# Both rotary products in one VectorE instruction, and a new order of the calls on all engines, in a fused attention and feed-forward kernel

## What was changed

The two rotary products become one instruction over 2 x 512 columns. It doesn't swap halves while reading; the sine table is stored rotated by half a head instead, and `join` on GpSimd swaps the halves of `t2` as it reads. The lists of calls of all engines are ordered anew; most of the new order is the old one counted from another starting point, and some calls change places. The shared banks are given out anew.

```diff
 BANK = {"Q": (0, 2,),
         "K": (0, 1,),
-        "PT": (0, 2,),
-        "V": (1, 3,),
+        "PT": (3, 0,),
+        "V": (1, 2,),
...
-        sq, t1, t2 = sb("sq", [P, 2, HD]), sb("t1", [P, 2, 2, HD]), sb("t2", [P, 2, HD])
+        sq, t12 = sb("sq", [P, 2, HD]), sb("t12", [P, 3, 2, HD])
+        t1, t2 = t12[:, 0:2], t12[:, 2]
...
             def join(n, g):
...
-                v = t1[:, n % 2, g, :]
-                nc.gpsimd.tensor_tensor(v, v, t2[:, g, :], ALU.add).then_inc(joined.sem, 1)
+                v = t1[:, n % 2, g, :].rearrange("p (h s d) -> p h s d", h=H, s=2)
+                turned = t2[:, g, :].rearrange("p (h s d) -> p h s d", h=H, s=2)[:, :, ::-1, :]
+                nc.gpsimd.tensor_tensor(v, v, turned, ALU.add).then_inc(joined.sem, 1)
...
             def rope(n, c):
...
-                tab = rot[:, n // NT % 2, :, n % NT, g, :]
-                bank, heads = pj[c % 2], H // 2
-                nc.vector.tensor_tensor(t1[:, n % 2, g, h:h + 512].rearrange("p (h d) -> p h d", h=heads),
-                                               bank[:].rearrange("p (h d) -> p h d", h=heads),
-                                               tab[:, 0].unsqueeze(1).to_broadcast([P, heads, D]), ALU.mult)
-                turned_product(nc.vector, n, g, h, bank[:]).then_inc(roped.sem, 1)
+                bank, heads = pj[c % 2], 512 // D
+                both = [P, 2, heads, D]
+                nc.vector.tensor_tensor(t12[:, n % 2:3:2 - n % 2, g, h:h + 512].rearrange("p k (h d) -> p k h d", h=heads),
+                                        bank[:].rearrange("p (h d) -> p h d", h=heads).unsqueeze(1).to_broadcast(both),
+                                        rot[:, n // NT % 2, :, n % NT, g, :].unsqueeze(2).to_broadcast(both),
+                                        ALU.mult).then_inc(roped.sem, 1)
...
 # VectorE
             for s in SLOTS:
...
+                norms(s + 1, 6)
+                norms(s + 1, 7)
                 input_low(s + 2)
-                norms(s + 1, 7)
                 norms(s + 1, 8)
+                residual(s - 1)
                 sums(s)
-                residual(s - 1)
                 rope(s + 2, 0)
                 reciprocals(s)
                 centre(s - 1)
                 rope(s + 2, 1)
                 rope(s + 2, 2)
+                causal_add(s - 1)
                 variances(s - 1)
                 causal_max(s + 2)
+                causal_bias(s + 2)
                 rope(s + 2, 3)
+                standardise(s - 1)
+                affine(s - 1)
+                sums_of_squares(s + 2)
+                maxima(s + 1)
+                gated_values(s - 1, 0)
+                subtract(s + 1)
+                gated_values(s - 1, 1)
+                norms(s + 2, 0)
+                gated_values(s - 1, 2)
+                norms(s + 2, 1)
+                causal_reciprocal(s + 2)
+                norms(s + 2, 2)
+                causal_normalise(s + 2)
+                norms(s + 2, 3)
+                norms(s + 2, 4)
+                norms(s + 2, 5)
+                layer_output(s - 1)
...
 # TensorE
             for s in SLOTS:
...
-                transpose_p(s - 3, 0)
-                scores(s - 2, 2)
                 transpose_p(s - 3, 1)
+                transpose_p(s - 3, 0)
                 hidden(s - 4, "GATE")
                 scores(s - 2, 3)
+                hidden(s - 4, "VALUE")
                 values(s - 3, 0)
-                hidden(s - 4, "VALUE")
                 values(s - 3, 1)
+                values_in(s - 2, 0)
                 values(s - 3, 2)
-                values_in(s - 2, 0)
                 values(s - 3, 3)
                 ffn_out(s - 4)
                 attend(s - 3, 0)
                 attend(s - 3, 1)
+                causal_project(s)
                 project(s, 0)
+                causal_transpose(s - 1)
                 values_in(s - 2, 1)
-                causal_project(s)
+                causal_out(s - 3)
                 project(s, 1)
+                transpose_qk(s - 1, 0, 0)
                 mean(s - 3)
-                transpose_qk(s - 1, 0, 0)
-                causal_transpose(s - 1)
+                transpose_qk(s - 1, 0, 1)
+                project(s, 2)
...
 # tables()
-    tab = np.stack([cos[:, None, :] * both, (sin * sign)[:, None, :] * both], 0)
+    tab = np.stack([cos[:, None, :] * both, np.roll((sin * sign)[:, None, :] * both, D // 2, 2)], 0)
```

More of the change, by code:

```diff
@@ L57 @@
 CAUSAL = STEPS - 1
-DRAIN = 7
+DRAIN = 6
 SLOTS = range(-5, STEPS + DRAIN)
@@ L90 @@
         "U": (0, 3,),
-        "A_QKV": (2,),
+        "A_QKV": (3,),
         "A_SCORES": (3,),
-        "A_PT": (3,),
-        "A_MIX": (2,),
-        "A_OUT": (0,),
+        "A_PT": (0,),
+        "A_MIX": (0,),
+        "A_OUT": (2,),
         "MEAN": (1,),
         "VAR": (2,),
-        "SPREAD": (1,),
+        "SPREAD": (2,),
         "ATTN": (1,)}
@@ L102 @@
 for s in SLOTS:
[L103 to L108, removed]
+    JOBS += [("VAR", s - 4, 0),
              ("A_MIX", s - 2, 0),
              ("SPREAD", s - 4, 0),
+             ("PT", s - 3, 1),
              ("PT", s - 3, 0),
-             ("PT", s - 3, 1),
              ("GATE", s - 4, 0),
+             ("VALUE", s - 4, 0),
              ("U", s - 3, 0),
              ("U", s - 3, 1),
-             ("VALUE", s - 4, 0),
              ("V", s - 2, 0),
@@ L119 @@
              ("ATTN", s - 3, 0),
+             ("A_QKV", s, 0),
+             ("A_PT", s - 1, 0),
              ("V", s - 2, 1),
-             ("A_QKV", s, 0),
+             ("A_OUT", s - 3, 0),
+             ("Q", s - 1, 0),
              ("MEAN", s - 3, 0),
-             ("Q", s - 1, 0),
-             ("A_PT", s - 1, 0)]
+             ("Q", s - 1, 1),
+             ("A_SCORES", s, 0),
+             ("K", s - 1, 0),
+             ("K", s - 1, 1)]
 JOBS = [job for job in JOBS if (causal if job[0].startswith("A_") else valid)(job[1])]
@@ L319, in input_of @@
             return xs[:, n // NT % 2]
[L321 to L327, removed]
         block = ctx.enter_context(nc.Block())
@@ L432, in _ @@
             for s in SLOTS:
+                load_pieces(s + 4, 1)
+                duplicate_values(s + 3, 1)
+                load_pieces(s + 4, 2)
                 load_pieces(s + 4, 3)
+                duplicate_values(s + 3, 0)
                 load_pieces(s + 5, 0)
[L435 to L438, removed]
             for t in range(NT):
@@ L733, in _ @@
             for s in SLOTS:
[L734 to L749, removed]
                 square(s, 2)
-                causal_pT(s - 1)
                 keys(s - 1, 0)
@@ L756, in _ @@
                 causal_exp(s)
-                next_weights_high(s - 1)
                 probabilities_out(s - 2, 0)
@@ L761, in _ @@
                 gelu(s - 3, 1)
-                first_weights_high(s, 3)
+                gelu(s - 3, 2)
+                warm_exp(s)
+                values_copy(s - 1, 0)
+                values_out(s - 2, 0)
+                values_out(s - 2, 1)
+                input_high(s + 1)
+                exponentials(s - 1)
+                next_weights_high(s)
+                causal_qkv(s + 1)
+                first_weights_high(s + 1, 1)
+                causal_pT(s)
+                first_weights_high(s + 1, 2)
+                square(s + 1, 0)
+                values_copy(s - 1, 1)
+                square(s + 1, 1)
+                queries(s, 0)
+                centred_squares(s - 2)
+                first_weights_high(s + 1, 3)
+                queries(s, 1)
             nc.scalar.activation(warm[:, STEPS + 2:STEPS + 3], warm[:, 0:1], ACT.Silu)
@@ L1327, in _ @@
             for s in SLOTS:
[L1328 to L1333, removed]
                 variance(s - 4)
-                causal_scores(s - 1)
+                scores_open(s - 2)
                 causal_mix(s - 2)
-                scores_open(s - 2)
                 scores(s - 2, 0)
                 scores(s - 2, 1)
+                scores(s - 2, 2)
                 spread(s - 4)
+                transpose_p(s - 3, 1)
                 transpose_p(s - 3, 0)
-                scores(s - 2, 2)
-                transpose_p(s - 3, 1)
                 hidden(s - 4, "GATE")
                 scores(s - 2, 3)
+                hidden(s - 4, "VALUE")
                 values(s - 3, 0)
-                hidden(s - 4, "VALUE")
                 values(s - 3, 1)
+                values_in(s - 2, 0)
                 values(s - 3, 2)
-                values_in(s - 2, 0)
                 values(s - 3, 3)
@@ L1354, in _ @@
                 attend(s - 3, 1)
+                causal_project(s)
                 project(s, 0)
+                causal_transpose(s - 1)
                 values_in(s - 2, 1)
-                causal_project(s)
+                causal_out(s - 3)
                 project(s, 1)
+                transpose_qk(s - 1, 0, 0)
                 mean(s - 3)
-                transpose_qk(s - 1, 0, 0)
-                causal_transpose(s - 1)
```

(8 more changed lines are left out.)

## What the kernel has to compute

```python
def attn_layer(x, Wqkv, qs, ksc, Wo):            # x: 512 x 128 of one sequence
    q, k, v = split_heads(x @ Wqkv)              # 16 heads of 64 each
    q = l2norm(q) * qs
    k = l2norm(k) * ksc
    q = q * cos * scale + rotate_half(q) * sin * scale
    k = k * cos / scale + rotate_half(k) * sin / scale
    return local_attention(q, k, v) @ Wo         # windows of 32, this one and the one before
def ffn_layer(x, g, bln, W1, b1, W2, b2):
    xn = layernorm(x) * g + bln
    a, gate = split(xn @ W1 + b1)
    return a * gelu(gate) @ W2 + b2
xn = layernorm(x)
y = xn
for i in range(6):
    y = attn_layer(shift_tokens(y)) + y
    y = ffn_layer(shift_tokens(y)) + y
out = x + causal_attention(xn) * silu(y)
```

## The kernel as it stood

| | |
|---|---|
| time, median of 2 runs | 469.95 us (468.49 to 471.4) |
| profiled execution, its own time | 468.74 us |
| its span on the slowest core (core 3) | 466.9 us |
| spans of the 8 cores | 461.0 to 466.9 us |
| busy TensorE products / weight loads | 429.8 us (92%) / 353.5 us (76%) |
| busy VectorE | 387.1 us (83%) |
| busy ScalarE | 340.5 us (73%) |
| busy GpSimd | 321.2 us (69%) |
| share of TensorE in the chain that ended last | 88% |

### Profiler output for the unedited kernel

The page is one execution under the profiler, slowest core; times in us unless marked ns, Lnnn a source line. Parts: engine busy times, 40 slices in busy tenths (PEclk is TensorE's granted clock), DMA queues, the critical chain, the costliest instruction groups (busy, mean ns, idle before and its releaser), DMA issues.

```text
span 466.9 us, 19540 instructions; the slowest of 8 cores (461.0 to 466.9 us)
## 1 busy us (share of the span) xinstructions
PE 429.8 (92%) x8230; PEld 353.5 (76%) x8230; DVE 387.1 (83%) x859; ACT 340.5 (73%) x607; POOL 321.2 (69%) x204
## 2 busy tenths in 40 slices
PE   4455999999999999999999999999999999999982
PEld 4244788788888878888878888878888888887772
DVE  2578779988999998998988998989999899894434
ACT  2333667877878888788787787887888877877654
POOL 3787776876886796696696697688679659554200
PEclk9997989999999999999999999999999999999999
DMA  5623142253143154134154224224223312311200
GB/s 124 163 80 100 42 116 69 62 137 93 50 126 89 53 126 107 45 95 125 46 97 115 70 63 126 65 76 117 82 60 92 80 46 54 82 37 37 69 2 25
DMA packets 32327, 37.84 MB, mean 81 GB/s; under 512 B 5232, under 2 KB 23024, under 8 KB 32240
## 3 DMA queue, kind: packets, MB, share of 16 engines
q1 hardware_dynamic: 32240, 36.58, 30.4%
HBM read 18.21 MB, written 0.26 MB: 40 GB/s over the span
## 4 chain that ended last, share of the span: by engine, by line
PE 88%; DVE 4%; ACT 3%; issue 2%; DMA 2%; SPq 1%; POOL 1%; ACTq 0%; POOLq 0%; DVEq 0%
PE ring L1080 46%; PE pj L1080 16%; PE sc L1080 10%; PE ring L1113 9%; PE ring L1153 5%; DMA qsc_sb<-qsc_dram 2%; PE ring L1229 1%; DVE norm_v L823 1%; SPq L340 1%; ACT sq L576 1%; DVE t L325 0%; POOL w_lo L474 0%; DVE norm_v L833 0%; DVE t L811 0%; ACT L765 0%
## 5 line engine op out<-in xcount | busy, mean ns | idle before, releaser
L506 POOL TENSOR_TENSOR t<-t,norm_r 128x1024 f32<-128x1024 f32 x48 | 90.4, 1904 | 90.8 <-DVE norm_r L794 90.8
L496 POOL TENSOR_TENSOR t<-t 128x1024 f32<-128x1024 f32 x48 | 112.6, 2367 | 3.5 <-DVE t L325 3.3
L576 ACT ACTIVATE sq<-pj 128x512 f32<-128x512 f32 x96 | 57.5, 598 | 37.5 <-PE pj L1080 34.1
L811 DVE TENSOR_TENSOR t<-pj,rot 128x512 f32<-128x512 f32 x96 | 66.1, 688 | 21.2 <-ACT sq L576 19.6
L325 DVE TENSOR_TENSOR t<-pj,rot 128x512 f32<-128x512 f32 x96 | 65.3, 680 | 0.0
L1080 PEld LDWEIGHTS ring<-pT,v 64*64 64x64 f32 x2304 | 51.8, 134 | 16.8 <-issue 14.3
L1080 PE MATMUL pj<-w_hi,xs_hi 128*128 128x512 f32 x96 | 46.5, 484 | 17.3 <-DVE xs_lo L953 13.6
L1080 PE MATMUL ring<-pT,v 64*64 64x32 f32 x2304 | 60.1, 222 | 1.0 <-issue 0.9
L823 DVE TENSOR_REDUCE norm_v<-sq 128x32 f32<-128x2048 f32 x24 | 54.6, 2275 | 0.0
L516 POOL TENSOR_TENSOR pn<-e,den 128x1024 f32<-128x1024 f32 x24 | 45.7, 1906 | 12.8 <-DVE den L887 12.8
L1080 PE MATMUL ring<-values_sb,wo_sb 128*128 128x128 f32 x384 | 50.8, 287 | 1.3 <-ACT values_sb L625 1.3
(11 more groups left out here) (119 smaller groups left out, 955.8 us busy)
## 6 DMA issues: line engine op xcount, KB each, us to landing
v<-v_sb SPq DMA_DIRECT2D x96, 128.0 KB, 2.4
wst<-wqkv_dram SPq DMA_DIRECT2D x66, 128.0 KB, 2.8
v<-v_sb SPq DMA_DIRECT2D x84, 64.0 KB, 2.0
wo_sb<-wo_dram SPq DMA_DIRECT2D x24, 128.0 KB, 3.0
wf_sb<-wf_dram SPq DMA_DIRECT2D x18, 134.5 KB, 2.5
wf_sb<-wf_dram SPq DMA_DIRECT2D x6, 134.0 KB, 3.1
qsc_sb<-qsc_dram SPq DMA_DIRECT2D x6, 128.0 KB, 4.9
v<-wqkv_dram SPq DMA_DIRECT2D x6, 128.0 KB, 4.5
```

The source lines that it names most:

```text
L496: nc.gpsimd.tensor_tensor(v, v, t2[:, g, :], ALU.add).then_inc(joined.sem, 1)
L506: nc.gpsimd.tensor_tensor(v, v, norm_r[:, n % NORMS, g * H:g * H + H].unsqueeze(2).to_broadcast([P, H, D]), ALU.mult).then_inc(normed.sem, 1)
L576: nc.scalar.activation(sq[:, c // 2, h:h + 512], pj[c % 2][:], ACT.Square).then_inc(squared.sem, 1)
L811: nc.vector.tensor_tensor(t1[:, n % 2, g, h:h + 512].rearrange("p (h d) -> p h d", h=heads), bank[:].rearrange("p (h d) -> p h d", h=heads ...
```

## Forecast, written ahead of the run

The prediction took TensorE to bound the steady part, about 404 of 470 us. It took off 3.5 us for the order and perhaps half a microsecond for table loads: 470 - 4 = 466 us, from 460 to 473.

## On the chip

Run time went up by 5.4%.

The changed kernel takes 497.99 us (median of 11 runs, 495.05 to 504.14), the kernel before 472.94 us beside it (10 runs). The ratio is 1.0542, with a 95% interval of 1.0487 to 1.0597: 5.4% slower, where 1% faster was forecast. The ratio is that of undisturbed runs, and the profiled execution took 506.1 us, longer than any timed one, so its spans overstate the loss.

A forecast was written before the change was run, and what follows sets the result against it.

The forecast's parts named there:

- The step that failed: Whole kernel: the new order of calls takes 3.5 us off; the only new wait seen was for the gated values.
- 16.82 us for each tile: TensorE between two first projections: work nearly throughout, for each of 24 tiles, so about 404 of the 470 us.
- The merged rotary product: VectorE: one product at 1.21 us replaces two of 0.69 and 0.68 us; its saved time counts for nothing more.
- GpSimd's swapped read: GpSimd's sum: even if slower it is hidden, since GpSimd idled 86.2 us waiting for the norms.
- The saving on VectorE: Merged rotary product on VectorE: saves at most 0.16 us each, so 0.6 us a tile.
- The strongest way to the slower side: Feed-forward's second product waits for VectorE's subtraction: 0.3 us on each of 24 tiles, 7 us, ending near 473 us.
- The gain from the order: TensorE's mean behind four Q transposes, residual ahead of the sum of exponentials: half of 7.3 us counted, 3.5 us off.
- The row behind the term: Profile row: the weight load of the mean on TensorE waited for the residual 21 times, 7.3 us in all.
- The norms that were put into VectorE's wait for the layer output: VectorE: norms 4 and 5 move ahead of the layer output, into a wait of 12.4 us in 24 times.
- The half microsecond for fewer table loads of ScalarE: The drain at the kernel's end: fewer table loads of ScalarE may give back half a microsecond.

## Afterwards

### Why the prediction was wrong

**The main cause** is a late DMA copy. TensorE's weighting by the values reads copies of a step's values that SyncE issues in two halves. In the old list of SyncE the first half of a step's copies stood ahead of the second. In the new list each slot issues the second half, then pieces of weights, and only then the first half. The copies land after TensorE has come to the products that read them. With that one call moved ahead, and all the rest of the change kept, the kernel took 467.99 us instead of 497.99 (ratio to the kernel before 0.9881 instead of 1.0542). With SyncE's new list alone in the old kernel it took 531.72 us (ratio 1.1252, 1.1107 to 1.1397).

**The step that failed** is what the forecast made of the new order. It took TensorE's 16.82 us for each tile as given, counted the waits that the order removes (3.5 us), and on the other side saw one new wait, for the gated values. New waits for DMAs were put at nothing, with no row and no reason. That most of the new order is the old one counted from another starting point doesn't hold for SyncE. In a slot of the kernel before, the last issue of the copies ended at 218.80 us and TensorE began to read them at 224.22, 5.4 us later and without a wait. In a slot of the changed kernel the last issue ended at 165.54, 0.75 us before TensorE was ready; that copy landed 5.1 us after the start of its issue, at about 170.06, and TensorE's products started at 170.10, after a wait of 3.81 us. The other term that the forecast put at nothing is the clock: it fell behind such waits.

**The size.** The loss has two parts, and in that slot they can be read off. It is 24.54 us long, where the old kernel had 16.82, so 7.7 us are lost. 3.81 us are the wait. The products between the wait and the next projection take 10.03 us at a granted clock of 0.50 to 0.54; with the early copy the same stretch takes 6.1 us (122.03 to 128.13) at 1.00. That makes 3.9 us. Over the kernel, on the slowest core of the profiled execution: TensorE's waits ahead of products into the shared banks without a named releaser, nearly all in front of the weighting by the values, are 21.3 us from 50 to 450 us. The clock lost (1 - 0.946) x 504.2 = 27.2 us of full-speed time, where the old kernel lost (1 - 0.987) x 466.9 = 6.1. Together, 42 us, they more than cover the 37.3 us by which the spans differ (the timed medians differ by 25 us). So, as an estimate, about half of the loss is the wait and half the clock.

Not every wait lowered the clock. Behind five of them (3.45, 2.06, 3.81, 2.59 and 1.58 us) it was 0.50 to 0.66 over the next 5 us; behind one of 1.78 us, and behind all those of 1.24 us or less, it stayed at 1.00. By the clock in windows of 5 us, these five waits, 13.5 us in all, were followed by some 20 us of lost full-speed time. That the idle time lowered the clock is shown by the changed kernel with ten extra products on TensorE in each step, just before it waits for the copies, and SyncE's list unchanged: the clock was 1.00 in every 50 us window from 50 to 450 us (the kernel took 515.37 us, with 55.7 us of work added). The Trainium skill, page "TensorE: Matmul & The Clock Gate", section "HAM oscillation — how this bites in real kernels", describes a kernel whose TensorE waits for a DMA in each step and restarts each time at the lower clock. The trace agrees for the five waits: 0.50 from 170 to 175 us, behind a wait of 3.81 us.

**The merged rotary product** was forecast at 1.21 us against 0.69 and 0.68, and as no gain in time by itself. It measured 1.221 us, and alone in the old kernel it gave a ratio of 0.9993 (0.9941 to 1.0045). This step was right, and so was that GpSimd's swapped read costs no time: its sum takes 2.364 us, and took 2.367. The saving on VectorE, at most 0.6 us a tile, was 5.4 us in all or 0.2 us a tile: the two old products overlapped, with 1.21 us from the start of the first to the next instruction (251.15 to 252.36), where the merged one, alone in the old kernel, has 1.14 (251.64 to 252.78).

**The strongest way to the slower side** was named as the subtraction between the gated values, at 0.3 us a step. It isn't the cause: with the early copy the subtraction stays where the change put it, the kernel is not slower than before, and TensorE waited for the gated values once from 50 to 450 us, 0.3 us. The new order does bring another wait, which the forecast didn't see: one set of products for the values (`values_in`) was moved ahead and now waits for the Gelu to free its bank, 19 times and 3.9 us in all with the early copy, never in the kernel before.

**The gain from the order**, 3.5 us for the mean and the residual, was meant for the whole of the change apart from what failed. With the early copy the kernel is at 0.9881 of the old one (0.9786 to 0.9976, from few runs), and 4 us lie inside. But with the mean put back as well it is at 0.9991 (0.9953 to 1.0029), so a gain in time isn't established. The row behind the term moved less than forecast. From the second projection to the third the old kernel takes 2.09 us (114.32 to 116.41) and the changed one with the early copy 1.99 (112.65 to 114.64); in the median of 22 steps it is 2.07 and 1.99, so about 2 us in 24 steps. And the move of the mean did nothing for it: with the mean put back ahead, the stretch is still 1.98 us and the wait for the residual stays away. The residual's earlier place is the likely reason, which no run tested alone. The norms that were put into VectorE's wait for the layer output cut that wait to 4.0 us in 9 times and brought no time that could be told apart. The half microsecond for fewer table loads of ScalarE didn't show: from 440 us on the old kernel has four of 1.28 us, and the changed one with the early copy has four as well.

### What to carry to other kernels

When the lists of all engines are reordered, do for each DMA what one does for each compute call: find its reader, and read the distance from the last issue to the moment at which the reader is ready, in the profile of the kernel before. A copy on the path belongs ahead of the prefetches in its queue: with it directly behind the other half but ahead of the weights, the same kernel took 473.15 us (ratio 1.0059) instead of 497.99 (1.0542). And price a new wait of TensorE by more than its length. Here five waits of 1.6 to 3.8 us, 13.5 us in all, cost some 20 us more in clock. The Trainium skill, page "DMA: Bandwidth & Descriptors", section "Issuing engines are not separate DMA queues", says that issuing DMAs from another engine saves only the sequencer's time; no run here shows it.

### What the runs showed of the hardware

Issuing a DMA takes SyncE 0.4 to 0.6 us as a rule, but single issues took 1.99 us (weights, at 160.09 us in the changed kernel) and up to 2.2 us (a copy of the values); that is time in which everything behind it in the list waits. From the start of the issue to the landing, the 128 KB copies of the values took 2.5 us in the median and 5.1 us at the worst in the changed kernel. With the extra products in front of the wait, the chain put 7.64 us between the start of one late copy's issue and its arrival, where the median in that kernel is 2.4 us.

The wait that the trace of the changed kernel put down to "issue" on the slowest core was a DMA wait: its end fits the landing of the last copy to 0.04 us, and other traces (one wait on another core, three in the old kernel with SyncE's new list, three with the extra products) name the copy. TensorE's busy time told little: with the early copy it is 420.7 us of 466.3 (90%), in the kernel before 429.8 of 466.9 (92%), for nearly the same time.
